# The ternary feed-forward and the routing of a two-layer kernel, joined into one unrolled stage

## The chip, the cores and the metric

The kernel runs on one NeuronCore of a Trainium2 chip. A time is the device time of one execution in microseconds; the kernel before is given by three runs, and the traces come from one further execution each that the hardware profiler recorded.

## What is computed

Inputs are x (4 x 512 tokens of 512 channels), a side input of the same shape and a condition vector for each of the four batches. There are two layers. In each, a bidirectional weighted recurrence over the side input gives a ratio (numerator over denominator, scanned forwards and backwards with a decay for each channel). What the layer's second half reads is

```
mixed = sigmoid(x) * ratio * (0.8 + 0.2 * tf)        # tf: sigmoid of the summed condition, one number a batch
layer 0: y = ternary_ffn(mixed)                      # 512 -> 2048 -> 512, ternary weights, 8-bit rounded activations
layer 1: y = mixture_of_experts(mixed)               # 32 experts, the best 4 for each token, plus a small half
x = x + y
```

The ternary feed-forward rounds each token's row to whole numbers after dividing by the row's largest magnitude, multiplies by gate and up weights, takes silu(gate) * up, normalises by the root of the mean square, rounds again and multiplies by the down weights. The routing of layer 1 takes logits = mixed @ gate_w.T, the four largest scores, and softmax weights over those four. All tokens count as 16 tiles of 128.

## The kernel before

Four stages follow one another, each a block in which the engines have instruction streams of their own and meet by semaphores; a block ends when all engines have ended.

`mix` (lines 165 to 566) runs the recurrences of both layers, 32 units of 512 channels by time steps, written out flat. `ratio_of` (line 523) writes the finished ratio of a unit into `ratio0` or `ratio1`, tiles of tokens by channels.

`bitnet` (line 569) is the ternary feed-forward. It walks over the 16 tiles in steps. Step i does the front of tile i+1 (`front_mix`, `front_amax`, `front_round`, `front_quant`, `turn_front`, `front_copy`), the four hidden chunks of 512 of tile i (`chunk`, `square`, `chunk_max` and the scalars at lines 877 to 885), and the back of tile i-1 (`b_quant` at line 861, 16 transposes at line 697, two copies back at line 749, 16 down products at line 683, the residual add at line 888). Steps 2 to 13 are a hardware loop of two steps a turn. The order within a step is written by hand for each engine, and each engine works it off in that order. GpSimd multiplies each hidden chunk by the layer-norm weight (line 797) and takes one power for each tile (line 801).

`route` (line 897) begins when `bitnet` has ended. For each tile: ScalarE takes tanh(x/2) (line 1060); VectorE multiplies it by the ratio and by the time gate `tfs` (lines 1141, 1146); TensorE transposes (line 1101), ScalarE copies back (line 1065), TensorE forms the logits (line 1108), ScalarE takes scores (lines 1070, 1071). VectorE finds the best four by a chain of 13 small instructions (lines 1167 to 1190), each of which waits for the one before; TensorE counts how many earlier tokens chose each expert (lines 1115, 1116), from which VectorE gets four places in the experts' lists. GpSimd writes the tile's token numbers to those places with four indirect transfers (line 1044). When all tiles are through, VectorE makes the table of the experts' tiles and the weights (lines 1207 to 1246), and SyncE reads the lists back (line 1021) and stores the weights (line 1025).

`experts` (line 1249) gathers rows by list, multiplies by the experts' weights and adds the results to the output; its weights are first loaded at line 1388.

Of the kernel before, what the change touches and what calls it, by code (L numbers as in the profile page):

```python
# [28 lines left out]
P = 128  # L29
# [14 lines left out]
E = 32  # L44
# [15 lines left out]
def setup(nc, A, S):  # L60

    with ExitStack() as ctx:
# [69 lines left out]
        def _(dve):  # L132
# [12 lines left out]
            for b in range(B):  # L145
                nc.vector.tensor_scalar(S["tfs"][:, b * TT:(b + 1) * TT], time[:, b:b + 1].to_broadcast([P, TT]), 0.1, 0.4,
                                        ALU.mult, ALU.add)
# [17 lines left out]
def mix(nc, A, S):  # L165

    with ExitStack() as ctx:
# [331 lines left out]
        def _(dve):  # L499
# [69 lines left out]
def bitnet(nc, A, S):  # L569


    with ExitStack() as ctx:
# [5 lines left out]

        th = sb("f_tanh", [P, C], F32)
        o = sb("f_mixed", [P, 2, C], F32)  # L580
# [13 lines left out]
        def ps(name, shape, dt):  # L594
            return ctx.enter_context(nc.psum_tensor(name, shape, dt))
# [3 lines left out]
        ps_f = ps("ps_front_T", [P, 1024], BF16)  # L599
        ps_b = [ps(f"ps_back_T{i}", [P, 1024], BF16) for i in range(2)]  # L600
        ps_y = ps("ps_down", [P, 512], F32)

        x_first = sem("b_x_first")
        x_rest = sem("b_x_rest")
        tanh = sem("b_tanh")
        scaled = sem("b_scaled")
# [32 lines left out]
        def col(ap, i):  # L639
            return ap[:, bass.ds(i, 1), :].rearrange("p a c -> p (a c)")  # L640
# [4 lines left out]
        def _(sp):  # L645
# [3 lines left out]
            sp.dma_start(S["rows"][TOKENS:TOKENS + P, :], S["zrow"][:].bitcast(F32)).then_inc(S["x_stored"], 16)  # L649
# [5 lines left out]
        def _(pe):  # L655
# [10 lines left out]
            def step(i, par, front, back, mid=True):  # L666
# [32 lines left out]
                if mid:  # L699
                    chunk(NCH - 1)  # L700
# [197 lines left out]

# [835 lines left out]
```

## Time and profile before

| | |
|---|---|
| median of three runs | 1207.49 us (1206.05 to 1211.04) |
| the profiled execution as timed | 1209.27 us |
| its span | 1207.3 us |
| mean granted TensorE clock | 0.916 of full |
| busy share PE / DVE / ACT / POOL | 81% / 65% / 58% / 52% |

PE is the tensor engine (PEld its weight loads), DVE the vector engine, ACT the scalar engine, POOL GpSimd, SP the sync engine; a q behind a name is the engine's instruction queue. The span is the time from the first to the last instruction; the timed execution has some 2 us around it. Busy shares are means over four stages with different limits, so the stages are looked at one by one below.

### The profile page before, as it was taken

To read this page: it belongs to the slowest core of one execution; us is meant where nothing else is said; L and a number is where in the kernel's file an instruction comes from. 1 tells how busy PE (TensorE), PEld (TensorE's weight loads), DVE (VectorE), ACT (ScalarE), POOL (GpSimd) and SP (SyncE) were. 2 spreads that over 40 slices of the span, in tenths; PEclk is the share of its full clock that TensorE was granted. 3 is DMA by queue.
4 is the path that set the end of the run, shared out by engine and by line. 5 is a ranking of instruction groups with operands and counts; after the bars stand their busy time and mean duration, and the time that the engine had idled before them with its cause. 6 is when DMAs were issued, how large, how long until landed. Compare 5 with 4: busy or idle time off the path is not lost.

```text
span 1207.3 us, 28009 instructions
## 1 busy us (share of the span) xinstructions
PE 972.0 (81%) x5998; PEld 791.2 (66%) x6017; DVE 788.7 (65%) x1632; ACT 694.4 (58%) x1196; POOL 626.0 (52%) x660
## 2 busy tenths in 40 slices
PE   4987788468887887766069999999898997888884
PEld 4987788434443443655058878888787886777773
DVE  6996999378888885665364564646556556555651
ACT  4989779767777775322064464545445455545641
POOL 2789798534444442477534544544544444444431
PEclk9999899889999998555579999999999999999997
DMA  6363632130000000111297567585866858867532
GB/s 205 115 209 110 220 96 71 34 116 18 17 26 17 17 18 18 71 44 44 56 332 194 108 144 208 100 217 116 213 125 175 201 124 228 198 145 190 119 53 35
DMA packets 107092, 143.33 MB, mean 119 GB/s; under 512 B 14848, under 2 KB 64384, under 8 KB 106912
## 3 DMA queue, kind: packets, MB, share of 16 engines
q1 hardware_dynamic: 86864, 98.88, 25.7%
q0 software_dynamic: 20176, 43.84, 19.1%
q8 instruction: 22, 0.36, 0.1%
q14 instruction: 30, 0.25, 0.1%
HBM read 112.22 MB, written 30.46 MB: 118 GB/s over the span
## 4 chain that ended last, share of the span: by engine, by line
PE 40%; issue 5%; DVEq 1%; DVE 1%; SPq 1%; DMA 1%; ACTq 1%; ACT 1%; POOL 0%; POOLq 0%
PE ps_e_gate L1501 4%; PE ps_rows_T L1492 4%; PE ps_e_out L1501 4%; PE ps_e_gate L1502 4%; PE ps_e_gate L1503 4%; PE ps_e_up L1501 4%; PE ps_e_up L1503 4%; PE ps_e_up L1502 4%; PE ps_e_out L1503 3%; PE ps_e_out L1502 3%; PE ps_hidden_T L1528 2%; PE ps_e_out L1505 1%; PE ps_e_out L1506 1%; DVEq L1328 1%; DMA e_stage_down<-in_L_ffn_Wd 1%
## 5 line engine op out<-in xcount | busy, mean ns | idle before, releaser
L1453 POOL DMA_INDIRECT out<-s_x,e_target x80 | 134.1, 1677 | 221.6 <-issue 148.1
L797 POOL TENSOR_TENSOR hidden_ln<-hidden,s_ln 128x512 f32<-128x512 f32 x64 | 89.9, 1406 | 130.4 <-DVE hidden L845 130.4
L1437 POOL DMA_INDIRECT s_x<-rows,e_index x81 | 94.3, 1165 | 75.4 <-POOL e_index L1434 75.4
L1501 PE MATMUL ps_e_gate<-e_gate_up_high,e_rows_T_high 128*128 x320 | 113.7, 355 | 0.0
L1595 ACT ACTIVATE s_x<-ps_e_out 128x512 f32<-128x512 f32 x80 | 47.3, 592 | 112.4 <-PE ps_e_out L1506 111.7
L1614 DVE TENSOR_TENSOR e_gate_up_low<-e_stage_gate_up,e_gate_up_high (+1 forms) x64 | 61.3, 958 | 61.0 <-ACT e_gate_up_high L1566 35.7
L1501 PE MATMUL ps_e_up<-e_gate_up_high,e_rows_T_high 128*128 x320 | 99.4, 311 | 0.2 <-DVE e_gate_up_low L1614 0.2
L1502 PE MATMUL ps_e_gate<-e_gate_up_low,e_rows_T_high 128*128 x320 | 99.5, 311 | 0.0
L1503 PE MATMUL ps_e_gate<-e_gate_up_high,e_rows_T_low 128*128 x320 | 99.4, 311 | 0.0
L1502 PE MATMUL ps_e_up<-e_gate_up_low,e_rows_T_high 128*128 x320 | 99.0, 309 | 0.0
L1503 PE MATMUL ps_e_up<-e_gate_up_high,e_rows_T_low 128*128 x320 | 98.9, 309 | 0.0
L1566 ACT ACTIVATE e_gate_up_high<-e_stage_gate_up (+1 forms) x64 | 54.0, 844 | 72.5 <-SPq L1405 39.6
L1492 PE MATMUL ps_rows_T<-s_ident,s_x 128*128 128x128 f32 x324 | 53.0, 287 | 52.7 <-issue 25.0
L1501 PE MATMUL ps_e_out<-e_down_high,e_hidden_T_high 128*128 x160 | 68.0, 425 | 27.1 <-issue 19.4
L1492 PEld LDWEIGHTS ps_rows_T<-s_ident,s_x 128*128 128x128 f32 x324 | 35.4, 142 | 82.9 <-issue 57.7
L1044 POOL DMA_INDIRECT lists<-token_of,place x64 | 65.7, 1026 | 37.2 <-issue 23.9
L334 PE MATMUL ps_den<-s_ident,forward 128*128 128x128 f32 x256 | 54.2, 295 | 33.8 <-DVE backward L521 18.4
L1625 DVE COPY e_row_weight<-s_x 128x1 f32 x81 | 12.2, 151 | 105.4 <-issue 105.3
L1643 DVE SCALAR_TENSOR_TENSOR e_hidden<-ps_e_up,e_row_weight,e_silu 128x256 f32<-128x256 f32 x80 | 38.7, 484 | 53.5 <-PE ps_e_up L1503 32.3
L671 PE MATMUL ps_gate<-s_wT,f_quant_T 128*128 128x512 bf16 x249 | 67.7, 395 | 3.0 <-ACT f_quant_T L731 2.7
L676 PE MATMUL ps_up<-s_wT,f_quant_T 128*128 128x512 bf16 x247 | 67.2, 388 | 0.8 <-issue 0.4
L334 PEld LDWEIGHTS ps_den<-s_ident,forward 128*128 128x128 f32 x256 | 40.9, 201 | 37.7 <-issue 25.8
(219 smaller groups left out, 3188.7 us busy)
## 6 DMA issues: line engine op xcount, KB each, us to landing
e_stage_gate_up<-in_L_ffn_Wg SPq DMA_DIRECT2D x32, 384.0 KB, 5.6
e_stage_gate_up<-in_L_ffn_Wu SPq DMA_DIRECT2D x32, 384.0 KB, 6.8
s_x<-in_gate_T SPq DMA_DIRECT2D x16, 512.0 KB, 5.5
s_x<-in_up_T SPq DMA_DIRECT2D x16, 512.0 KB, 5.0
s_x<-in_down_T SPq DMA_DIRECT2D x16, 512.0 KB, 5.1
e_stage_down<-in_L_ffn_Wd SPq DMA_DIRECT2D x32, 256.0 KB, 2.9
e_stage_down<-in_L_ffn_Wd SPq DMA_DIRECT2D x64, 128.0 KB, 4.5
key<-in_side_T SPq DMA_DIRECT2D x16, 256.0 KB, 5.6
```

The source lines that it names most:

```text
L334: nc.tensor.matmul(out[:, here], fwd[q][l][:, here], S["ident"][:], start=True, stop=False)
L671: last = nc.tensor.matmul(ps_gate[n % 2][:], qT[:, par, k, :], S["wT"][0][:, k, n * 512:(n + 1) * 512], start=(k == 0), stop=(k == CT - 1))
L676: last = nc.tensor.matmul(ps_up[n % 2][:], qT[:, par, k, :], S["wT"][1][:, k, n * 512:(n + 1) * 512], start=(k == 0), stop=(k == CT - 1))
L797: nc.gpsimd.tensor_tensor(hp[:, par, n * 512:(n + 1) * 512], h[:, n % 2, :], S["ln"][:, n * 512:(n + 1) * 512], ALU.mult).then_inc(hp_done, 1)
L1044: nc.gpsimd.indirect_dma_start(S["lists"], bass.IndirectOffsetOnAxis(place[par][:, k:k + 1], 0), token[par][:], None, bounds_check=P * 512 ...
L1437: nc.gpsimd.indirect_dma_start(x[:, n, :], None, S["rows"], bass.IndirectOffsetOnAxis(idx[:, n:n + 1], 0), bounds_check=TOKENS + P - 1).th ...
L1453: nc.gpsimd.indirect_dma_start(S["out"], bass.IndirectOffsetOnAxis(to[:, n:n + 1], 0), y[:, n, :], None, bounds_check=TOKENS + P - 1, oob_ ...
L1492: last = nc.tensor.transpose(ps_x[:, k * P:(k + 1) * P], x[:, n % XS, k * P:(k + 1) * P], S["ident"][:])
L1501: nc.tensor.matmul(out, lhs_hi[:, at], rhs_hi(k), start=(k == 0), stop=False)
L1502: nc.tensor.matmul(out, lhs_hi[:, at], rhs_lo(k), start=False, stop=False)
L1503: last = nc.tensor.matmul(out, lhs_lo[:, at], rhs_hi(k), start=False, stop=(k == parts - 1 and stacked is None))
L1614: last = nc.vector.tensor_tensor(lo, src, hi.bitcast(F32), ALU.subtract)
```

## The change

`bitnet` and `route` become one function, `bitnet_route`, and one block, written out flat for 20 steps. In step i the routing of tile i-2 is begun (tanh, product with the ratio, transposes, copy, logits, scores), the top-four chain of tile i-3 runs on VectorE, and the four indirect transfers of tile i-4 are issued by GpSimd between the hidden products of tile i. Steps 0 and 1 have no routing; steps 16 to 19 have no hidden chunks. The time gate is no longer multiplied into each mixed tile: `ratio_of` multiplies it into the ratio in `mix`. The mixed rows are written over the ratio tiles. The PSUM tiles of the routing lie in those of the feed-forward, with waits for each turn. The row of zeros gets a quarter of its length and is read four times over. The table work at the end is as before, on tiles that lie in `hidden_ln`.

```diff
-                nc.vector.tensor_tensor(S["ratio"][l][:, b * TT:(b + 1) * TT, ct * P:(ct + 1) * P],
-                                        rden[:, l, :].rearrange("p (n c) -> p n c", n=TT),
-                                        ps_num[u % 4][:].rearrange("p (n c) -> p n c", n=TT), ALU.mult).then_inc(ratio, 1)
+                nc.vector.scalar_tensor_tensor(out=S["ratio"][l][:, b * TT:(b + 1) * TT, ct * P:(ct + 1) * P],
+                                               in0=rden[:, l, :].rearrange("p (n c) -> p n c", n=TT), scalar=S["tfs"][:, b:b + 1],
+                                               in1=ps_num[u % 4][:].rearrange("p (n c) -> p n c", n=TT),
+                                               op0=ALU.mult, op1=ALU.mult).then_inc(ratio, 1)
...
+        ps_r, ps_l = (b[:].bitcast(F32)[:, 0:E] for b in ps_b)
+        ps_c = ps_r
+        ps_o = ps_y
+        ps_tab = ps_gate[0]
...
+        FRONT_LAG, BACK_LAG, SCATTER_LAG = 2, 3, 4
+        STEPS = TILES + SCATTER_LAG
...
         def steps(eng, step):
 
-            step(0, 0, front=True, back=False)
-            step(1, 1, front=True, back=True)
-            with eng.Fori(1, TILES // 2 - 1) as ii:
-                step(ii * 2, 0, front=True, back=True)
-                step(ii * 2 + 1, 1, front=True, back=True)
-            step(TILES - 2, 0, front=True, back=True)
-            step(TILES - 1, 1, front=False, back=True)
-            step(TILES, 0, front=False, back=True, mid=False)
+            for i in range(STEPS):
+                step(i, i % 2, i // 2, Parts(i))
...
         # tensor engine, a step after the third chunk
                         last.then_inc(q2_turned, 1)
-                if mid:
+                if on.route_front:
+                    turn_mixed(i - FRONT_LAG, par)
+                if on.mid:
                     chunk(NCH - 1)
-                if back:
+                if on.route_back:
+                    rank_of(i - BACK_LAG, 1 - par)
+                if on.back:
                     pe.wait_ge(x_done, done(j))
+                    if on.route_front:
+                        pe.wait_ge(oT_done, done(i - FRONT_LAG + 1))
                     down(0)
-                if front:
+                if on.front:
                     turn_front(i + 1, 1 - par)
-                if back:
+                if on.route_front:
+                    logits_of(i - FRONT_LAG, par)
+                if on.back:
                     down(1).then_inc(down_done, 1)
...
         # scalar engine, a step
                     chunk(1)
+                if on.route_front:
+                    mixed_tanh(i - FRONT_LAG)
                     square(0)
                     chunk(2)
                     back_copy(0)
+                if on.route_front:
+                    mixed_copy(i - FRONT_LAG)
                     front_round(i + 1, 1 - par)
...
                     front_copy(i + 1, 1 - par)
+                if on.route_front:
+                    score_of(i - FRONT_LAG, par)
                     square(3)
...
         # GpSimd, a step
+                if on.scatter:
+                    name_tokens()
+                    scatter(0)
+                    scatter(1)
+                hidden(0)
+                if on.scatter:
+                    scatter(2)
+                hidden(1)
+                if on.scatter:
+                    scatter(3)
+                hidden(2)
+                hidden(3)
...
         # vector engine: the front product and the routing's
-                link(base, 1, nc.vector.scalar_tensor_tensor(out=th[:], in0=th[:], scalar=1.0, in1=col(S["ratio"][0], i),
-                                                             op0=ALU.add, op1=ALU.mult))
-                link(base, 2, nc.vector.tensor_scalar(o[:, par, :], th[:], S["tfs"][:, bass.ds(i, 1)], None, ALU.mult))
+                nc.vector.scalar_tensor_tensor(out=col(S["ratio"][0], i), in0=th[:], scalar=1.0, in1=col(S["ratio"][0], i),
+                                               op0=ALU.add, op1=ALU.mult).then_inc(gated, 1)
...
+            def gate(r):
+                dve.wait_ge(rtanh, done(r + 1))
+                v.scalar_tensor_tensor(out=col(S["ratio"][1], r), in0=rth[:], scalar=1.0, in1=col(S["ratio"][1], r),
+                                       op0=ALU.add, op1=ALU.mult).then_inc(mixed, 1)
...
         # vector engine, a step (the parts of the feed-forward without their conditions)
+                    affine()
                     chunk(0)
+                    best()
                     front_mix(i + 1, 1 - par)
+                    best_index()
                     nc.vector.tensor_scalar(q2[:], hp[:, 1 - par, :], -ROUND, QP, ALU.add, ALU.min).then_inc(q2_done, 1)
+                    expert_of()
                     chunk(1)
+                    gate(i - FRONT_LAG)
+                    one_hot()
                     front_amax(i + 1, 1 - par)
+                    choose()
                     chunk(2)
+                    count()
                     front_quant(i + 1, 1 - par)
                     chunk_max(0)
                     chunk(3)
+                    hot_ranks()
                     chunk_max(1)
+                    ranks()
                     chunk_max(2)
+                    places()
...
                     nc.vector.scalar_tensor_tensor(out=col(S["x"], j), in0=ps_y[:], scalar=bs[:, 1 - par, 7:8],
                                                    in1=col(S["x"], j), op0=ALU.mult, op1=ALU.add).then_inc(x_done, 1)
+                if on.route_back:
+                    place_of()
```

The helpers named there hold the same instructions as the lines of `route` that they replace; `affine` to `place_of` are the 13 of the chain, in its order, each with a wait for the one before it.

## Rows read from the trace of the kernel before

**Rows 1.** Busy time by stage: from:to, length, PE, PEld, DVE, ACT, POOL (instructions), PEclk, DMA, GB/s.

```profile
0.00:237.17 237.17, 185.20 (x1542) 180.69 (x1543) 199.07 (x236) 190.80 (x294) 186.58 (x173) 0.96 0.40 131
237.17:482.08 244.91, 196.32 (x1070) 95.14 (x1088) 190.97 (x416) 176.49 (x290) 98.77 (x80) 0.93 0.10 35
482.08:598.27 116.19, 64.53 (x262) 54.72 (x262) 67.14 (x274) 25.08 (x66) 69.92 (x81) 0.52 0.14 46
598.27:1207.30 609.03, 525.92 (x3124) 460.62 (x3124) 331.50 (x706) 302.05 (x546) 270.75 (x326) 0.97 0.67 162
```

**Rows 2.** Timeline of routing (start, us, engine, line); scatter durations min/median/max, ns.

```profile
493.79 0.17 DVE L1190 SCALAR_TENSOR_TENSOR place<-rank_high,place_f 128x4 uint32<-128x4 int32 x1
495.00 1.25 POOL L1044 DMA_INDIRECT lists<-token_of,place  x1 [9.22 <-issue]
...
587.35 0.99 POOL L1044 DMA_INDIRECT lists<-token_of,place  x1 [0.89 <-POOL token_of L1039]
...
591.20 0.97 POOL L1044 DMA_INDIRECT lists<-token_of,place  x1 [0.30 <-issue]
598.27 0.39 SPq L1388 DMA_DIRECT2D e_stage_small_gate_up<-in_L_ffn_cWg  x1
...
L1044 POOL DMA_INDIRECT lists<-token_of,place x64: 967/973/1463, 495.0 to 591.2; - x64
```

**Rows 3.** Busy time of two ternary steps, between residual adds.

```profile
275.12:289.81 14.69, 12.30 (x65) 5.77 (x65) 11.83 (x27) 10.85 (x18) 6.22 (x5) 0.88 0.05 19
289.81:303.55 13.74, 12.35 (x72) 6.00 (x72) 11.80 (x28) 10.88 (x19) 6.25 (x5) 1.00 0.05 20
```

**Rows 4.** Timeline of DVE: the residual adds of tiles 0, 13, 14 and 15.

```profile
275.12 0.74 DVE L888 SCALAR_TENSOR_TENSOR s_x<-ps_down,b_scalars,s_x 128x512 f32<-128x512 f32 x1
...
458.32 0.74 DVE L888 SCALAR_TENSOR_TENSOR s_x<-ps_down,b_scalars,s_x 128x512 f32<-128x512 f32 x1
470.45 0.74 DVE L888 SCALAR_TENSOR_TENSOR s_x<-ps_down,b_scalars,s_x 128x512 f32<-128x512 f32 x1
481.33 0.75 DVE L888 SCALAR_TENSOR_TENSOR s_x<-ps_down,b_scalars,s_x 128x512 f32<-128x512 f32 x1 [7.40 <-PE ps_down L683]
```

**Rows 5.** Timeline of DVE within one ternary step.

```profile
347.43 0.68 DVE L820 SCALAR_TENSOR_TENSOR f_tanh<-f_tanh,s_ratio 128x512 f32<-128x512 f32 x1
348.26 1.26 DVE L822 TENSOR_SCALAR f_mixed<-f_tanh,s_tfs 128x512 f32<-128x512 f32 x1
349.65 1.23 DVE L861 TENSOR_SCALAR b_quant<-hidden_ln 128x2048 bf16<-128x2048 f32 x1
...
352.35 0.21 DVE L828 TENSOR_SCALAR f_scalars<-f_scalars,s_wscale 128x1 f32<-128x1 f32 x1
352.48 0.20 DVE L829 TENSOR_SCALAR f_scalars<-f_scalars,s_wscale 128x1 f32<-128x1 f32 x1
...
352.79 0.15 DVE L831 TENSOR_SCALAR f_scalars<-f_scalars 128x1 f32<-128x1 f32 x1
...
356.09 0.75 DVE L845 SCALAR_TENSOR_TENSOR hidden<-ps_up,f_scalars,silu 128x512 f32<-128x512 f32 x1 [1.24 <-ACT square_junk L744]
...
359.71 0.21 DVE L885 TENSOR_SCALAR b_scalars<-b_scalars 128x1 f32<-128x1 f32 x1
```

**Rows 6.** Timeline of ACT in the same step.

```profile
346.23 2.10 ACT L758 ACTIVATE hidden_ln<-hidden_ln,s_round,b_scalars 128x2048 f32<-128x2048 f32 x1 [0.88 <-DVE b_scalars L885]
...
352.98 0.81 ACT L725 ACTIVATE f_mixed<-f_mixed,s_round,f_scalars 128x512 f32<-128x512 f32 x1 [0.28 <-DVE f_scalars L831]
```

**Rows 7.** Groups by line: engine, operation, count, busy us, mean ns, idle before.

```profile
L527 DVE TENSOR_TENSOR s_ratio<-s_x,ps_num 128x512 f32<-128x512 f32 x32 | 21.1, 660 | 14.1 <-POOL s_x L465 14.1
```

**Rows 8.** Busy time of one tile's top-four chain; the routing's gate product by line.

```profile
575.10:579.30 4.20, 1.06 (x4) 0.93 (x4) 2.53 (x13) 0.00 (x0) 3.29 (x4) 0.50 0.02 0
L1141 DVE SCALAR_TENSOR_TENSOR r_gated<-r_tanh,s_ratio 128x512 f32<-128x512 f32 x16 | 11.0, 690 | 0.9 <-ACT r_tanh L1060 0.4
```

More of the change, by code:

```diff
@@ L143, in _ @@
             link(nc.vector.tensor_scalar(half[:], time[:], 0.5, 0.5, ALU.mult, ALU.add))
[L145 to L147 removed]
+            nc.vector.tensor_scalar(S["tfs"][:], time[:], 0.1, 0.4, ALU.mult, ALU.add)
             dve.wait_ge(decay0, 1)
@@ L605, in bitnet @@
         tanh = sem("b_tanh")
+        gated = sem("b_front_gated")
         scaled = sem("b_scaled")
@@ new lines, in bitnet_route @@
+        assert RANK == E * JT
+        rth = th
+        oT = sb("r_mixed_T", [P, CT, P], F32)
+        score = sb("score", [P, 2, E], F32)
+        top = sb("top", [P, 8], F32)
+        topi = sb("top_index", [P, 8], U32)
+        expert = sb("expert", [P, K], F32)
+        hot = sb("one_hot", [P, K, E], F32)
+        times = sb("one_hot_times", [P, K, E], F32)
+        chosen = sb("chosen", [P, TILES, E], F32)
+        before = sb("before", [P, 2, E], F32)
+        rank = sb("rank", [P, K], I32)
@@ L664, in turn_front, with turn_mixed, logits_of, rank_of @@
                 last.then_inc(q_turned, 1)
-            def step(i, par, front, back, mid=True):
+            def turn_mixed(r, par):
+                pe.wait_ge(mixed, done(r + 1))
+                pe.wait_ge(x_done, done(r + 1))
+                for k in range(CT):
+                    last = nc.tensor.transpose(ps_o[:, k * P:(k + 1) * P], col(S["ratio"][1], r)[:, k * P:(k + 1) * P], S["ident"][:])
+                last.then_inc(turned, 1)
+            def logits_of(r, par):
+                pe.wait_ge(oT_done, done(r + 1))
+                pe.wait_ge(scored, done(r))
+                pe.wait_ge(q2T_done, done(min((r + FRONT_LAG) * 2, 2 * TILES)))
+                for k in range(CT):
+                    last = nc.tensor.matmul(ps_l, oT[:, k, :], S["gate_wT"][:, k, :], start=(k == 0), stop=(k == CT - 1))
+                last.then_inc(logits, 1)
+            def rank_of(r, par):
+                pe.wait_ge(routed, done(r + 1))
+                pe.wait_ge(q2T_done, done(min((r + BACK_LAG - 1) * 2 + 1, 2 * TILES)))
+                if r:
+                    pe.wait_ge(rchain, r * LINKS - 2)
+                else:
+                    pe.wait_ge(cleared, 1)
+                nc.tensor.matmul(ps_r, S["tri"][:], col(chosen, r), start=True, stop=False)
+                nc.tensor.matmul(ps_r, S["ones"][:], before[:, par, :], start=False, stop=True).then_inc(ranked, 1)
+            def step(i, par, ii, on):
                 def chunk(n):
@@ new lines, in choose, with count @@
+                def choose():
+                    after(5, bare=False)
+                    v.tensor_reduce(col(chosen, r), hot[:].rearrange("p k e -> p e k"), AX.X, ALU.add).then_inc(routed, 1)
+                def count():
+                    dve.wait_ge(ranked, done(r))
+                    dve.wait_ge(routed, done(r + 1))
+                    if r == 0:
+                        dve.wait_ge(cleared, 1)
+                    v.scalar_tensor_tensor(out=before[:, 1 - rpar, :], in0=col(chosen, r), scalar=float(RANK),
+                                           in1=before[:, rpar, :], op0=ALU.mult, op1=ALU.add)
@@ new lines, in hot_ranks, with ranks, places @@
+                def hot_ranks():
+                    dve.wait_ge(ranked, done(r + 1))
+                    v.tensor_tensor(times[:], hot[:], ps_r.unsqueeze(1).to_broadcast([P, K, E]), ALU.mult).then_inc(rchain, 1)
+                def ranks():
+                    after(6, bare=False)
+                    with nc.allow_low_precision("one non-zero integer below 2**24 in each sum"):
+                        v.tensor_reduce(rank[:], times[:], AX.X, ALU.add).then_inc(rchain, 1)
+                def places():
+                    after(7)
+                    v.scalar_tensor_tensor(out=placef[:], in0=expert[:], scalar=float(JT), in1=rank[:],
+                                           op0=ALU.mult, op1=ALU.add)
+                    v.tensor_scalar(high[:], rank[:], 16, None, ALU.logical_shift_right).then_inc(rchain, 1)
```

559 lines of the change are left out of this document (232 added, 327 removed).

## The prediction

> **What bounds the kernel now.** I read the busy time of each engine by stage first, then the ends of the ternary steps, then one step in order of time, then routing by line and on GpSimd's queue. The chain that ended last is no help for this change: it begins at 598.7 us, in the experts stage, behind all that is edited.
>
> The stages stand one after another [rows 1]: recurrence 237.2 us, ternary feed-forward 244.9, routing 116.2, experts 609.0. In routing no compute engine is full (VectorE 67.1 of 116.2, ScalarE 25.1); what sets its pace is GpSimd's queue, which scatters four indirect writes for each tile. First scatter of the first tile at 495.00, first of the last at 587.35 [rows 2]: 92.35 / 15 = 6.16 us a tile, about 16 x 6.16 = 98.5 of the 116.2. In the ternary stage GpSimd is busy for 6.25 of 13.74 us a step [rows 3], so the scatters have room there.
>
> A ternary step is 13.74 us at full granted clock and 14.69 where the clock fell [rows 3]; from the residual add of tile 0 to that of tile 13, (458.32 - 275.12) / 13 = 14.09 on average [rows 4]. Inside [rows 5, 6]: VectorE does the mixing (0.68, then the time gate in 1.26), b_quant, a hidden chunk, and ends the front scalars at 352.94. ScalarE then rounds (352.98) and does silu, the second copy-back and the second square. VectorE's fourth hidden chunk stood 1.24 us for that square and starts at 356.09, 3.15 after the scalars' end. From there to the end of the back scalars (359.92) is VectorE's own work, 3.83 us. So the step is a ring: VectorE until the front scalars, ScalarE until the second square, VectorE until the back scalars, which release ScalarE's next rounding.
>
> **The change part by part.** The sum goes against the profiled run (span 1207.3, 1209.27 us as timed); the median of the three runs shown is 1207.49, and I apply the difference to that.
>
> *Recurrence, +1.6 us.* The ratio becomes a three-operand product that reads PSUM. Before, 660 ns [rows 7]; the nearest rows are the residual add from PSUM, 0.74 us [rows 4], and the same form without PSUM, 690 ns [rows 8]. So +0.03 to +0.09 for each of 32, some 27 of them where VectorE is the full engine (199.1 of 237.2 us busy [rows 1]): 0.8 to 2.4. Below nothing is excluded, as the form does one operation more. I take 0.06 x 27 = 1.6. One time-gate instruction for four in the setup is about -0.3, inside the error.
>
> *Ramp and steps without routing, -3.9 us.* In a step the time-gate instruction holds VectorE from 348.26, 0.15 after the mixing product, until b_quant at 349.65: 1.4 us [rows 5]. It goes. Tile 0's front loses 0.5; step 0, which has a stall of ScalarE behind it, 1.1; step 1, the full 1.4 (b_quant needs ScalarE's rounding, which ended at 348.33 [rows 6], so that does not take its place): -3.0. Step 2 has the routing's gate product (0.69 [rows 8], 0.62 net of the overlap) but none of the top-k chain: -0.8. I round down the rest.
>
> *Steps 3 to 14, +0.9 us each, +10.8.* The routing of one tile on VectorE is 13 small instructions, 2.53 us of busy time and 4.20 us from end to end when each waits for the one before [rows 8], plus the gate product. Between them now stand other instructions, so the waits for one's own result should vanish. Placed on the ring: (a) before the front scalars: best, index, expert, one-hot and gate product, by spacing of the starts 0.67 + 0.62 = 1.29, by full durations 1.63, against 1.41 removed: -0.1 to +0.2; I keep -0.33 as the low end, where the first also lose their idle gaps. (b) choose and count fall under the 1.24 us in which VectorE waits for the square: nothing; without that cover 0.4. (c) After the fourth chunk: one-hot times rank, ranks, two place operations: +0.73 to +0.89. (d) Between the back scalars and the next step's first chunk: place and affine, +0.26 to +0.38. Sum +0.66 to +1.49 on VectorE's ring. Nearest to the spaced end, because the rows of a step show small instructions 0.13 apart where nothing is waited for (352.35 and 352.48 [rows 5]): +0.9, a mean step of 15.0.
>
> The others fit under that. ScalarE: 10.88 busy a step [rows 3] + 25.08 / 16 = 1.57 a tile of routing [rows 1] = 12.5; its extra tanh and copy stand while it waits for PE's transposes. PE: 12.35 [rows 3] + routing's 64.53 / 16 = 4.03 a tile at a granted clock of 0.52 [rows 1], so 2.1 at full clock = 14.4: it fits, by little. GpSimd: 6.25 + 6.16 = 12.4, and about 1 us at a step's start, since place of the tile to scatter is VectorE's last act of the step before and the first scatter then began 1.04 us later (493.96 to 495.00 [rows 2]): 13.4. Behind the waiting scatter stands the hidden-times-weight product of chunk 0, due at 0.8 us and now at some 3.2; its first reader on VectorE comes at 7, so it costs nothing. The queue of SyncE only stores later; nobody waits for that before the experts.
>
> The Trainium skill ("SBUF - State Buffer", section "SBUF: two separate sides") speaks against this overlap: while VectorE holds the port that it shares with GpSimd, GpSimd cannot write descriptors, and a transfer of about 620 ns took about 3100 ns. The rows here: 64 scatters at 967 / 973 / 1463 ns (min, median, max) beside VectorE's gate products [rows 2], a stretch of at most 0.5 us. By rows a step is not bound by GpSimd; by the page's 3.1 us it would be an estimated 8.5 us slower on GpSimd. That result is the third rival.
>
> *Step 15, +1.2; step 16, +0.7.* Step 15 has no front part and was 12.13, step 16 was 10.88 [rows 4]. In step 15 nothing of VectorE's is removed, and ScalarE's copy (0.6) and the 0.73 come in; in step 16 the transposes of the mixed tile and the logits (some 1.6 of the 2.1 us) stand between PE's products, less what waits hid.
>
> So tile 15's residual add ends at 482.08 + 1.6 - 3.9 + 10.8 + 1.2 + 0.7 = 492.5, 10.4 later.
>
> *Routing stage, -91.7.* Behind that add only three tiles are left to scatter (13, 14, 15). Place of tile 13 follows at +0.2, its first scatter 1.04 later, two periods of 6.16 to the last tile, and 4.82 for its four (587.35 to 592.17 [rows 2]). The routing stage's first tile had its place at 493.96, 11.9 us after the stage's begin at 482.08 with nothing prepared; tile 15's should be ready no later than that after the add, and GpSimd asks for it at 0.2 + 12.3 = 12.5, so VectorE does not bind, by little. 0.2 + 1.04 + 12.32 + 4.82 = 18.4, and 6.1 from there to the first load of the experts, as before (592.17 to 598.27 [rows 2]). Sum 24.5 in place of 116.2.
>
> *Experts, 0.* Same code; the four zero-row transfers in smaller pieces stand ahead of the gathers, with 3 us until VectorE asks for the first rows.
>
> Total +10.4 - 91.7 = -81.3: 1209.27 - 81.3 = 1128.0 for the profiled run, 1207.49 - 81.3 = 1126.2 as median. I say 1126.
>
> **Rivals.**
> 1. The small instructions vanish in VectorE's idle time, and a step stays at 14.09. For: 13.74 - 11.80 = 1.94 us idle a step [rows 3]; against: only 1.24 of it stands where choose and count are. 12 x 0.9 = 10.8 less: 1115.
> 2. PE takes over. For: in routing it is busy for 64.53 / 16 = 4.03 us a tile [rows 1]; 12.35 + 4.03 = 16.4, if these products cost there what they cost here. Against: the granted clock was 0.52 there, 1.00 in most ternary steps. 12 x 1.4 = 17 more: 1143.
> 3. Slower than before: VectorE and GpSimd exclude each other, and each scatter stretches. With scatters of s us, a full GpSimd queue needs 6.25 + 6.16 + 4 (s - 0.97) a step [rows 2, 3]. The gain is gone at 15.0 + 81.3 / 12 = 21.8 us a step, so at s = 3.3 us; the longest seen is 1.46. At 1.46 GpSimd needs 14.4, and still does not bind; at 2.2 (0.97 + one b_quant of 1.23 [rows 5]), 17.3, which gives 1154. By the page's 3.1 us, as an estimate, 20.9 and 1197.
> 4. The routing does not overlap (a lag wait that holds VectorE until PE's last product, say): the 4.20 us chain stands whole in each step, +3.3 on 15.0: 1166. Against: each wait is for a result of one to two steps back.
>
> **How the numbers follow.** Forecast 0.55 (1119 to 1133), rival 1 0.17, rival 2 0.18, rival 3 0.06 (half of it beyond the old time), rival 4 0.04. The range holds the first three and their errors of 3 to 5 us: 1112 to 1148. A measurement of this kernel can tell about 0.5%, 6 us, from no change. Only rival 3's far end (0.03) is slower, 0.02 lies near no change, 0.95 is faster.
>
> **What would show it.** Right: no stage between the last residual add and the experts longer than 25 us; residual adds 14.7 to 15.3 apart from tile 2 on; scatters of 1.0 to 1.5 us within the steps; the fourth chunk still waiting for the second square, by about 1 us; the ratio product 0.68 to 0.75. Wrong: residual adds over 16 us apart, with PE full (rival 2) or with scatters over 2 us (rival 3); VectorE idle in front of a routing instruction (rival 4); an experts stage that is not 609 us.

## The result and the profile after

The changed kernel takes 1125.87 us (median of four runs, 1123.7 to 1127.48), the kernel before 1208.51 (four runs, 1206.05 to 1211.04): a ratio of 0.932, with a 95% interval of 0.930 to 0.934. The profiled execution took 1123.7 us with a span of 1122.0, 85.3 less than before; the mean granted clock is 0.956 (0.916).

Busy time by stage, which answers [rows 1]; columns are us, then busy us of PE, PEld, DVE, ACT and POOL (instructions), PE's granted clock, DMA share and GB/s:

```profile
0.00:237.00 237.00, 183.66 (x1542) 179.04 (x1543) 199.18 (x233) 190.80 (x294) 186.25 (x173) 0.97 0.39 131
237.00:489.11 252.11, 219.36 (x1299) 119.70 (x1324) 223.50 (x599) 194.44 (x350) 161.32 (x147) 0.95 0.14 51
489.11:513.27 24.16, 5.07 (x26) 3.68 (x26) 13.25 (x61) 3.42 (x6) 12.60 (x14) 0.60 0.19 44
513.27:1122.00 608.73, 526.18 (x3124) 460.97 (x3124) 332.00 (x706) 301.99 (x546) 267.79 (x326) 0.97 0.68 162
```

The joined stage lasts 252.1 us up to the end of the last residual add (the ternary stage alone lasted 244.9), what is left of routing 24.2 (116.2), the experts are unchanged. So 92.0 us went in routing, and 7 came back in the steps.

One step of the changed kernel on VectorE, which answers [rows 5] (start, us, engine, line, operation, and in brackets the idle time before it and what ended it):

```profile
404.90 0.74 DVE L1170 SCALAR_TENSOR_TENSOR s_x<-ps_down,b_scalars,s_x 128x512 f32<-128x512 f32 x1
...
407.24 1.21 DVE L1124 TENSOR_SCALAR b_quant<-hidden_ln 128x2048 bf16<-128x2048 f32 x1
...
409.70 0.28 DVE L1074 TENSOR_TENSOR one_hot<-s_iota_e,expert 128x128 f32<-128x128 f32 x1
...
412.32 1.41 DVE L1086 SCALAR_TENSOR_TENSOR before<-chosen,before 128x32 f32<-128x32 f32 x1
413.65 0.41 DVE L1026 TENSOR_SCALAR f_quant<-s_ratio 128x512 bf16<-128x512 f32 x1
413.98 0.67 DVE L1045 TENSOR_REDUCE chunk_max<-hidden_ln 128x1 f32<-128x512 f32 x1
414.58 0.73 DVE L1040 SCALAR_TENSOR_TENSOR hidden<-ps_up,f_scalars,silu 128x512 f32<-128x512 f32 x1
...
416.88 0.62 DVE L1100 SCALAR_TENSOR_TENSOR place_f<-expert,rank 128x4 f32<-128x4 f32 x1
...
419.35 0.74 DVE L1170 SCALAR_TENSOR_TENSOR s_x<-ps_down,b_scalars,s_x 128x512 f32<-128x512 f32 x1
```

GpSimd beside it:

```profile
406.57 2.01 POOL L973 DMA_INDIRECT lists<-token_of,place  x1 [2.40 <-DVE place L1108]
408.89 0.98 POOL L973 DMA_INDIRECT lists<-token_of,place  x1 [0.30 <-issue]
409.89 1.28 POOL L960 TENSOR_TENSOR hidden_ln<-hidden,s_ln 128x512 f32<-128x512 f32 x1
411.34 1.02 POOL L973 DMA_INDIRECT lists<-token_of,place  x1 [0.17 <-issue]
412.38 1.29 POOL L960 TENSOR_TENSOR hidden_ln<-hidden,s_ln 128x512 f32<-128x512 f32 x1
```

The step is 14.45 us, and VectorE shows no idle gap worth the name. But the running count (`before`, 32 numbers a row) is in the record for 1.41 us: it starts at 412.32, GpSimd's product of chunk 1 at 412.38, and both end at 413.7. That is a wait, shown as work. In the first step with a top-four chain no scatter delays GpSimd, and the waits lie elsewhere:

```profile
290.25 2.12 DVE L1124 TENSOR_SCALAR b_quant<-hidden_ln 128x2048 bf16<-128x2048 f32 x1
...
293.63 1.36 DVE L1074 TENSOR_TENSOR one_hot<-s_iota_e,expert 128x128 f32<-128x128 f32 x1
...
297.32 0.18 DVE L1086 SCALAR_TENSOR_TENSOR before<-chosen,before 128x32 f32<-128x32 f32 x1
...
299.54 0.75 DVE L1040 SCALAR_TENSOR_TENSOR hidden<-ps_up,f_scalars,silu 128x512 f32<-128x512 f32 x1 [1.12 <-ACT square_junk L896]
```

Here the count is 0.18, while b_quant and the one-hot comparison are 0.9 and 1.1 longer than in the step above; the step took 15.79 (287.99 to 303.78). Reductions of one operand (0.67) and instructions that read PSUM (0.73 to 0.75) are the same in both.

### The profile page after: what moved, and what is told of

The parts are those of the page before. It is cut to its first block, busy times and chain, and to the rows that moved or that the text cites. A ratio compares the mean times of both kernels' runs of the same rounds, so it can differ in the third digit from the quotient of the medians.

```text
span 1122.0 us, 27070 instructions
## 1 busy us (share of the span) xinstructions
PE 934.3 (83%) x5991; PEld 763.4 (68%) x6017; DVE 767.9 (68%) x1597; ACT 690.7 (62%) x1196; POOL 628.0 (56%) x660
## 4 chain that ended last, share of the span: by engine, by line
PE 41%; issue 6%; DVEq 2%; DVE 2%; SPq 1%; DMA 1%; ACT 1%; ACTq 0%; POOL 0%; POOLq 0%
PE ps_e_gate L1486 4%; PE ps_rows_T L1477 4%; PE ps_e_gate L1488 4%; PE ps_e_gate L1487 4%; PE ps_e_out L1486 4%; PE ps_e_up L1486 4%; PE ps_e_up L1487 4%; PE ps_e_up L1488 4%; PE ps_e_out L1488 3%; PE ps_e_out L1487 3%; PE ps_hidden_T L1513 2%; PE ps_e_out L1490 2%; PE ps_e_out L1491 1%; DVEq L1312 1%; DMA e_stage_down<-in_L_ffn_Wd 1%
## 5 line engine op out<-in xcount | busy, mean ns | idle before, releaser
L973 POOL DMA_INDIRECT lists<-token_of,place x64 | 78.2, 1222 | 49.8 <-DVE place L1108 34.1
L960 POOL TENSOR_TENSOR hidden_ln<-hidden,s_ln 128x512 f32<-128x512 f32 x64 | 83.6, 1318 | 39.9 <-DVE hidden L1040 24.3
```

What stands on the lines that cost most here:

```text
L960: nc.gpsimd.tensor_tensor(hp[:, par, n * 512:(n + 1) * 512], h[:, n % 2, :], S["ln"][:, n * 512:(n + 1) * 512], ALU.mult).then_inc(hp_done, 1)
L973: nc.gpsimd.indirect_dma_start(S["lists"], bass.IndirectOffsetOnAxis(place[par][:, k:k + 1], 0), token[par][:], None, bounds_check=P * 512 ...
```

## The experiments

**How much is the time gate, how much the joining?** `e1_gate_in_mix` is the kernel before with the time gate moved and nothing else: the ratio products in `mix` are the change's, routing's gate loses its second product, and the ternary front becomes

```diff
-                link(base, 1, nc.vector.scalar_tensor_tensor(out=th[:], in0=th[:], scalar=1.0, in1=col(S["ratio"][0], i),
+                link(base, 1, nc.vector.scalar_tensor_tensor(out=o[:, par, :], in0=th[:], scalar=1.0, in1=col(S["ratio"][0], i),
                                                              op0=ALU.add, op1=ALU.mult))
-                link(base, 2, nc.vector.tensor_scalar(o[:, par, :], th[:], S["tfs"][:, bass.ds(i, 1)], None, ALU.mult))
```

> The kernel before with one part of the change alone: the mix multiplies the time gate into both ratios, and the instruction that did it is gone from the ternary front and from the routing's gate; the stages stay one behind the other. Theory by the prediction's step (what is removed is gained): tile 0's front 0.5, step 0 1.1, fourteen steps at 1.41, about 21 us, so 1187. Rival, read from the changed kernel (VectorE waits for GpSimd's product inside whichever two-operand or converting instruction meets it): the removed instruction took 1.26 to 1.38 us only because it met GpSimd's product of chunk 0 (0.49 at 242.90, where GpSimd was idle), and b_quant behind it now meets it, as in the changed kernel at 262.92 (2.20), 276.39 (1.96) and 290.25 (2.12) where it had 1.23. Then b_quant is 1.9 to 2.2 here, a step is 13.84 (the changed kernel's from 274.15 to 287.99) less its gate product of 0.6 = 13.2 against 13.73 to 13.96 undisturbed before, and the gain about 0.5 + 0.5 + 14 x 0.6 = 9 us: 1199. The ends of the recurrence: the prediction adds 1.6 us, the changed kernel shows 237.0 against 237.17.

Measured 1195.58 (ratio 0.990, 0.988 to 0.992), a gain of about 12 us where the prediction's step gives 21. Span 1196.0. In one of its steps, VectorE's b_quant and the start of PE's transposes (timeline), and the busy time of that step:

```profile
278.82 1.77 DVE L861 TENSOR_SCALAR b_quant<-hidden_ln 128x2048 bf16<-128x2048 f32 x1 [0.44 <-ACT hidden_ln L759]
...
280.73 1.06 PE L698 MATMUL ps_back_T<-s_identb,b_quant 128*128 128x128 bf16 x16 [1.58 <-DVE b_quant L861]
```

```profile
276.38:289.64 13.26, 11.62 (x68) 5.64 (x68) 11.07 (x26) 10.81 (x18) 6.23 (x5) 1.00 0.06 22
```

b_quant, 1.23 in [rows 5], is 1.77 to 1.96 in the steps here: it has taken over the wait that the removed instruction stood in. That instruction's 1.26 was 0.49 of work: tile 0's, in the trace of before, met nothing on GpSimd, whose first hidden product starts at 251.91.

```profile
242.90 0.49 DVE L822 TENSOR_SCALAR f_mixed<-f_tanh,s_tfs 128x512 f32<-128x512 f32 x1
```

Undisturbed steps fell from 13.78 (mean of nine) to 13.26 (mean of thirteen): 0.52, not 1.41.

Four of before's thirteen steps, 14.69 to 14.88, had lost about 1.0 each to the clock, and none did here. The trace of before, PE in one of the four steps and in the step after it, then busy time and granted clock (the last but two column) in the first:

```profile
308.64 1.89 PE L697 MATMUL ps_back_T<-s_identb,b_quant 128*128 128x128 bf16 x16 [2.25 <-DVE b_quant L861]
...
323.34 1.06 PE L697 MATMUL ps_back_T<-s_identb,b_quant 128*128 128x128 bf16 x16 [1.47 <-DVE b_quant L861]
```

```profile
308.00:310.00 2.00, 1.36 (x14) 1.37 (x14) 1.93 (x5) 0.21 (x1) 0.77 (x1) 0.63 0.00 0
310.00:312.00 2.00, 2.00 (x10) 0.94 (x9) 1.74 (x6) 1.51 (x2) 1.00 (x2) 0.51 0.00 0
```

PE had stood 2.25 us for b_quant when its clock fell to half (1.2 of 2.4 GHz). Before had eight such waits of 2.15 to 2.25, and the clock fell behind four of them; in the same steps it did not fall behind the shorter ones (up to 1.90), nor behind the 1.58 to 1.69 read in e1 and the 0.65 of the changed kernel. That is no limit, though: ahead of tile 0's residual add PE waits 1.62 to 1.63 for ScalarE's copy of the front, and there the clock fell in the changed kernel (0.55 and 0.60 from 258 to 262) and in e1, and did not in before and e2. In the steps the removal gave back 4 us, and of the 85.3 about 11 belong to the time gate (spans 1207.3 and 1196.0, one trace each) and 74 to the joining.

**Can the count be moved out of the way?** `e2_count_late`:

```diff
-                    pe.wait_ge(rchain, r * LINKS - 2)
+                    pe.wait_ge(placed, done(r))
...
-                if on.route_back:
-                    count()
                 if on.front:
                     front_quant(i + 1, 1 - par)
...
                 if on.route_back:
+                    count()
                     place_of()
```

> The changed kernel with one VectorE instruction moved: the running count of chosen rows (1.41 us in a step, 0.19 where GpSimd is idle) goes from behind the third hidden chunk to the end of the step, just ahead of the places, where GpSimd is idle. Theory 1 (VectorE's ring binds and the 1.22 us of the count's stretch stand on it): a step of 14.45 - 1.2 = 13.2, 11 steps, 1126 - 13 = 1113. Theory 2 (the fourth chunk waits for the second square anyway, which ended at 414.34 with the chunk at 414.58): the chunk's wait for the square is back with about 1 us and a step is 14.2 to 14.3: 1123 to 1124. Theory 3 (the stretch belongs to GpSimd's product, not to the count, and the next instruction that uses the same port takes it over): f_quant, 0.41 now, lasts about 1.4 and ends when the product of chunk 1 ends; a step stays within 0.15 of 14.45: 1124 to 1126.

Measured 1125.81 (0.931 to 0.935): no change, a step of 14.43.

```profile
403.62 0.74 DVE L1168 SCALAR_TENSOR_TENSOR s_x<-ps_down,b_scalars,s_x 128x512 f32<-128x512 f32 x1
404.28 0.18 DVE L1086 SCALAR_TENSOR_TENSOR before<-chosen,before 128x32 f32<-128x32 f32 x1
...
411.13 1.64 DVE L1026 TENSOR_SCALAR f_quant<-s_ratio 128x512 bf16<-128x512 f32 x1
```

Theory 3: the count is 0.18, f_quant behind it now 1.64. The wait belongs to the meeting, not to the instruction.

**Does the order on GpSimd, which is not full, matter?** `e3_hidden_first` puts each hidden product ahead of a scatter:

```diff
+                hidden(0)
                 if on.scatter:
                     name_tokens()
                     scatter(0)
-                    scatter(1)
-                hidden(0)
...
```

> The changed kernel with another order on GpSimd alone: in each step the hidden product of a chunk first and one scatter behind it (product 0, scatter 0, product 1, scatter 1, product 2, scatter 2, product 3, power, scatter 3), in place of two scatters ahead of product 0. GpSimd has room either way (12.4 of 14.45 us). By the prediction's model, in which the order on an engine that does not bind costs nothing: a step of 14.45, 1126. Theory (what meets what decides): the products fall back to the times of the step without scatters (289.62, 293.25, 297.54, 300.44 in the step from 287.99 to 303.78, which took 15.79), so b_quant is about 2.1 and one_hot about 1.4 in every step, both ahead of the front scalars, while the count is 0.19; a step of 15.6 to 15.9, 11 steps of +1.2 to 1.4: 1139 to 1141.

Measured 1131.71 (0.935 to 0.940), a step of 14.90: it matters, but by a third of what I expected. b_quant is 2.12 in every step as expected, but the comparison only 0.28, because the token copy and scatter 0, now between the products, delayed product 1 past it. In the step from 409.43 to 424.33, GpSimd's products 1 and 2, ScalarE's second square and VectorE's fourth chunk:

```profile
416.17 1.28 POOL L960 TENSOR_TENSOR hidden_ln<-hidden,s_ln 128x512 f32<-128x512 f32 x1
...
418.66 1.29 POOL L960 TENSOR_TENSOR hidden_ln<-hidden,s_ln 128x512 f32<-128x512 f32 x1
...
419.07 0.62 ACT L896 ACTIVATE square_junk<-hidden 128x512 bf16<-128x512 f32 x1
419.59 0.20 ACT L896 ACTIVATION_READ_ACCUMULATOR square_junk<-hidden 128x1 f32 x1
...
419.98 0.75 DVE L1041 SCALAR_TENSOR_TENSOR hidden<-ps_up,f_scalars,silu 128x512 f32<-128x512 f32 x1 [1.11 <-POOL hidden_ln L960]
```

The trace puts the fourth chunk's wait of 1.11 down to the GpSimd product that ended last, product 2 (419.95). But in the kernel that chunk waits for product 1, which had ended at 417.45, and for the second square, which ended at 419.79. So it is the square again: the front scalars end 0.91 later behind the longer b_quant, and everything up to the fourth chunk moves with them. From the fourth chunk to the next residual add the step is 0.42 shorter than the changed kernel's, mostly because the first place instruction takes 0.26 in place of 0.62.

**The tail.** `e4_place_ahead`:

```diff
+                if on.route_back and not on.mid:
+                    place_of()
                 if on.back:
                     dve.wait_ge(down_done, done(j + 1))
...
-                if on.route_back:
+                if on.route_back and on.mid:
                     place_of()
```

> The changed kernel with the place of tile 13 taken ahead of the last residual add on VectorE (it stood ready at 484.77 and waited behind the add until 489.03). By a tail that GpSimd's queue alone sets: all of 4.1 us, 1122. Theory: tile 13's four scatters move to about 485.9, but tile 14's places come at 493.3 less 0.1 as before, so tile 14's first scatter stands at 494.2 to 494.4 in place of 495.94 and the last of all ends 1.6 us earlier: the experts' first load at 511.6 to 511.8 in place of 513.27, 1124.2.

Measured 1126.58: no difference in time. The trace shows what the second theory said: tile 14's first scatter at 494.79, 6.3 us behind the last residual add where it had been 7.6, and the experts' first load at 511.83, 23.4 behind it where it had been 24.9. The experts then took 613.2 us where the changed kernel took 608.7, so 1.5 us can't be seen in the time.

**Two limits side by side.** The fourth chunk stood 0.24 us behind the second square (414.34). `e5_pool_pairs` moves GpSimd's product of chunk 1 ahead of scatter 2, `e9_square_only` the second square on ScalarE, `e6_pairs_square` does both, and `e7_places_gap` also moves the places:

```diff
                 hidden(0)
+                hidden(1)
                 if on.scatter:
                     scatter(2)
-                hidden(1)
...
                     back_copy(0)
+                if on.mid:
+                    square(1)
                 if on.route_front:
                     mixed_copy(i - FRONT_LAG)
...
+                    if on.route_back:
+                        places()
+                    dve.wait_ge(chain, base + 3)
```

> The changed kernel with one swap on GpSimd: scatter 2 and the hidden product of chunk 1 change places, so that the product starts at about 411.3 of the step read (it stood at 412.38) and ends at about 412.6, beside VectorE's small scalars and its third hidden chunk, which read one operand or PSUM. Moving the count did not help (f_quant took the 1.2 us over), so here the product goes. The count should last 0.2 to 0.5 in place of 1.41 and f_quant 0.4. Theory 1 (the second square ends at 414.34 in any case and the fourth chunk stood only 0.24 behind it): the fourth chunk waits for the square again, by about 1 us, and a step is 14.2 to 14.3: 1123 to 1124. Theory 2 (VectorE's port waits alone set the step): 13.3 to 13.5: 1114 to 1115.

> The changed kernel with one move on ScalarE: the square of chunk 1, whose input is ready at 409.2, goes from behind the second copy-back (413.62) to behind the first (410.3), ahead of the copy of the mixed tile and of the rounding. Theory 1 (two limits side by side, VectorE's stretched count and the second square, 0.24 apart): the square ends near 411.1, VectorE still comes to the fourth chunk at 414.6 because of the count's 1.41, and a step stays at 14.3 to 14.5: 1124 to 1126. Rival (the square sets the step, as in the kernel before, and the count only fills its wait): about 1 us a step goes: 1115.

> Both together: GpSimd's product of chunk 1 ahead of scatter 2, and the second square ahead of the mixed tile's copy. If the two limits stand side by side, neither alone gives more than 0.25 us a step and both together give about 1: a step of 13.4 to 13.7, where PE is the next (13.49 busy in a step of 14.45): 11 steps of -0.75 to -1.05, 1114 to 1118. If only one of them were the limit, this is no faster than that one alone.

> As the last, and the two place instructions (0.62 where GpSimd's product of chunk 3 runs, 0.15 else) go behind that product, into VectorE's wait for its own result among the back scalars, and in the tail the place of tile 13 stands ahead of the last residual add (1.6 us less in the trace of that experiment alone, though not in its time). If VectorE's own work still sets the step: another 0.5 to 0.6 a step, 13.0, and 1.6: 1108. If PE is full by now (13.49 busy): nothing more in a step, only the tail: 1113 to 1116.

Measured: 1124.59 (0.930 to 0.932) for e5, 1129.32 (0.932 to 0.936) for e9, 1153.74 for e6, 1153.1 for e7. The first fence is e5's timeline, the second e9's, the third e6's, the fourth e6's busy time:

```profile
416.10 0.75 DVE L1039 SCALAR_TENSOR_TENSOR hidden<-ps_up,f_scalars,silu 128x512 f32<-128x512 f32 x1 [1.11 <-ACT square_junk L896]
```

```profile
409.00 1.64 DVE L1075 TENSOR_TENSOR one_hot<-s_iota_e,expert 128x128 f32<-128x128 f32 x1
```

```profile
392.27 2.84 DVE L1074 TENSOR_TENSOR one_hot<-s_iota_e,expert 128x128 f32<-128x128 f32 x1
...
392.46 2.50 POOL L961 TENSOR_TENSOR hidden_ln<-hidden,s_ln 128x512 f32<-128x512 f32 x2
...
396.92 0.41 PE L779 MATMUL ps_back_T<-chosen,s_tri 128*128 128x32 f32 x2 [2.12 <-DVE chosen L1079]
```

```profile
398.00:400.00 2.00, 2.00 (x6) 0.72 (x5) 2.00 (x5) 1.47 (x3) 1.73 (x2) 0.50 0.01 0
```

e5 is theory 1: without the count's wait (it lasts 0.18) the square's is back, 1.11, and the step stays at 14.50. In e9 the square was out of the way, but the comparison met product 0 and took 1.64: a step of 14.69. e6's forecast (1114 to 1118) was wrong: the comparison waited for both products, 2.84; PE stood 2.12 to 2.14 for the chosen rows in ten steps, and its clock fell to half behind seven of these waits: steps of 15.9 where it did not fall, 17.6 in most where it did. e7, forecast at 1108 to 1116, does the same.

`e10_hot_ahead` and `e11_hot_places` exchange the comparison with the gate product, in e6 and in e7:

```diff
+                if on.route_back:
+                    one_hot()
                 if on.route_front:
                     gate(i - FRONT_LAG)
-                if on.route_back:
-                    one_hot()
```

> The slow kernel of the last group (GpSimd's products of chunks 0 and 1 together, second square ahead) with two VectorE instructions exchanged: the one-hot comparison goes ahead of the mixed tile's gate product. In the slow kernel the comparison started at 392.27, GpSimd's two products at 392.46, and it lasted 2.84 us, until both had ended; behind it PE stood 2.12 us for the chosen rows, and its clock was 0.50 from 398 to 400. Theory (nothing but this meeting made the slow kernel slow): the comparison is back at 0.28, VectorE comes to the gate product about 0.5 us before GpSimd starts, PE's wait for the chosen rows is under 1 us with the clock at 1.00 throughout, and the two moves then give what they were made for: a step of 13.4 to 13.7 with PE full, 1113 to 1117. Rival 1 (the meeting moves on: the gate product, which reads two operands, takes the wait of both products): 15.5 to 16 a step, 1140 or more. Rival 2 (the moves on GpSimd and ScalarE are slow by themselves): 1150 as before.

> The same exchange in the version that also has the two place instructions among the back scalars and tile 13's place ahead of the last residual add. If PE is full at 13.5 a step: as the other, less at most 1.6 in the tail: 1112 to 1116. If VectorE's work still sets the step: 0.5 less a step, 1108 to 1111. If the gate product meets both products: over 1140.

Measured 1170.51 and 1168.84, slower still: rival 1, with steps of 16.7 to 19.6 where it said 15.5 to 16. In e10:

```profile
397.11 0.28 DVE L1074 TENSOR_TENSOR one_hot<-s_iota_e,expert 128x128 f32<-128x128 f32 x1
397.31 3.63 DVE L1030 SCALAR_TENSOR_TENSOR s_ratio<-f_tanh,s_ratio 128x512 f32<-128x512 f32 x1
...
397.88 2.50 POOL L961 TENSOR_TENSOR hidden_ln<-hidden,s_ln 128x512 f32<-128x512 f32 x2
```

The gate product is recorded 0.57 us ahead of GpSimd's products and still ends 0.56 behind them: by these records nearly all of its 0.68 of work was done after they had ended. PE stood 3.3 us for it in eleven steps, and its clock fell behind nine of these waits; the steps of 16.7 are the other two. Reordering VectorE passes the wait on. So in the last two GpSimd waits for VectorE; `e13_spread` is e7 with that wait, and with scatter 3 behind the power:

```diff
                     scatter(1)
+                if on.route_back and on.mid:
+                    pool.wait_ge(rchain, (i - BACK_LAG) * LINKS + 5)
                 hidden(0)
```

> The slow kernel with GpSimd's products 0 and 1 together and the second square ahead (1153.7), and one wait more: before the product of chunk 0 GpSimd waits until VectorE's one-hot comparison of that step has ended. Exchanging the comparison with the gate product did not help, the gate product then lasted 3.63, though it had started 0.59 before GpSimd's products; so here GpSimd holds back. Theory (the meeting with GpSimd's two products is the whole of the loss): the comparison lasts 0.28 in every step, PE's wait for the chosen rows falls from 2.12 to under 1 us, the granted clock stays 1.00 in the steps, and a step falls from 15.9 and 17.6 to 13.5 to 14.6 (the upper end if VectorE's third maximum now waits for GpSimd's product of chunk 2, which stands behind scatters 2 and 3): 1114 to 1128. Rival (the two moves cost by themselves, or the wait makes GpSimd late for everything): over 15.5 a step, 1140 and more.

> As that, with the two place instructions among the back scalars, tile 13's place ahead of the last residual add, and scatter 3 behind the power, so that the products of chunks 2 and 3 are not held by it. Theory: no two-operand instruction of VectorE meets a product except the count with the end of product 1 (0.25 us at most); a step is what PE needs, 13.3 to 13.8, and the last tile's tail 1.6 less: 1110 to 1116, faster than the changed kernel by about 1%. Rival 1: one of the others (place, f_quant, gate) meets a product and takes 1.2 us: 14.5, 1124. Rival 2: GpSimd, now with its four products inside 6 us, is late for a maximum in each step: 14.5 and more.

Measured 1123.11 (0.928 to 0.932) for e12, e6 plus this one wait: 31 us back, which shows that the meeting, with the falls of the clock behind it, was the whole of e6's loss. Its step is 14.61, with VectorE waiting 1.27 us for product 2, the upper end that was expected. e13 takes 1108.91 (1106.13 to 1110.22; ratio 0.918, 0.916 to 0.920), 1.5% under the changed kernel by the two ratios (0.918 / 0.932) and 1.1 us under the 1110 to 1116 that were expected. Busy time of one of its steps, and three of VectorE's two-operand instructions in it:

```profile
394.17:407.68 13.51, 13.26 (x83) 7.61 (x84) 12.70 (x41) 11.83 (x23) 11.07 (x11) 1.00 0.12 40
```

```profile
399.14 0.28 DVE L1077 TENSOR_TENSOR one_hot<-s_iota_e,expert 128x128 f32<-128x128 f32 x1
...
401.76 0.30 DVE L1089 SCALAR_TENSOR_TENSOR before<-chosen,before 128x32 f32<-128x32 f32 x1
...
406.85 0.15 DVE L1103 SCALAR_TENSOR_TENSOR place_f<-expert,rank 128x4 f32<-128x4 f32 x1
```

None of these waits for more than about 0.1 us, the mixing and the gate product last 0.67 and 0.68, and PE's timeline of the steps from 300 to 461 shows no wait at all (the changed kernel's shows 0.65 and 0.26 in nearly every step): at 13.51 a step PE is the limit. Against e1's 13.26 without any routing in the step, the routing now costs 0.25 a step; in the changed kernel it costs 14.44 - 13.26 = 1.18.

## Why the prediction came out, step by step

| term | predicted | in the traces |
|---|---|---|
| recurrence | +1.6 | -0.2 |
| to tile 0's residual add | -3.0 | -0.8 |
| step 2 | -0.8 (with the ramp, -3.9) | -0.25 |
| steps 3 to 14 | +10.8 | +5.6 (174.66 against 12 x 14.09) |
| steps 15 and 16 | +1.9 | +2.1 and +0.6 |
| routing behind the last add | -91.7 | -92.0 |
| experts | 0 | -0.3 |
| sum | -81.3 | -85.3 |

The time came out because the large term did; that the median lies 0.1 us from the forecast is luck, as the sum is 4.0 us off, and the smaller terms missed by up to 5.2 us, some high and some low. The tail was read from GpSimd's queue, and GpSimd's queue set it. The tail's timeline (place of tile 13, first and last scatter, first load of the experts), which answers [rows 2]:

```profile
489.03 0.15 DVE L1108 SCALAR_TENSOR_TENSOR place<-rank_high,place_f 128x4 uint32<-128x4 int32 x1
...
490.03 0.99 POOL L973 DMA_INDIRECT lists<-token_of,place  x1 [5.38 <-DVE place L1108]
...
506.18 0.97 POOL L973 DMA_INDIRECT lists<-token_of,place  x1 [0.30 <-issue]
...
513.27 0.39 SPq L1372 DMA_DIRECT2D e_stage_small_gate_up<-in_L_ffn_cWg  x1
```

Place to first scatter 1.00 (1.04 taken), last scatter's end to the first load 6.1 (6.1), a tile's four scatters 5.91 (490.03 to 495.94; 6.16 taken), and the places of tiles 14 and 15 stood ready 1.6 and 2.9 us before GpSimd came to them.

The term that failed is the removed time gate, "-3.0" in the ramp. The prediction took 1.26 us from [rows 5] as what the instruction costs, and 1.41 with the gap, while the same instruction of tile 0 had 0.49. It weighed the shared port in one direction only, GpSimd waiting for VectorE (rival 3); in [rows 5] it was VectorE that waited. Hence e1's 0.52 a step, and in the ramp, where b_quant lasts 2.20 in place of 1.23, part of the -0.8 where -3.0 stood. Another part is the clock, which fell in this trace and not in that of before: e2 has the same code up to tile 0's add, its clock did not fall there, and it takes 35.96 us from the end of the recurrence to that add, where before takes 37.95 and the changed kernel 37.15. That is -2.0, still 1.0 short.

The ring itself held. Its three legs, from the residual add to the end of the front scalars, on to the fourth chunk, and on to the next add, are 6.83, 3.15 and 3.75 in the step of [rows 5], and 6.49, 3.19 and 4.77 in the changed kernel's step shown above. The "+0.9 a step" stood against a base of 14.09 that held the four falls of the clock. It came out as 14.44 - 14.09 = +0.35 in eleven steps and 1.7 in step 3; against the undisturbed 13.78 it is +0.66, the low end of the prediction's own +0.66 to +1.49, and the other 0.31 are the falls, which the prediction had kept. How the 0.66 splits depends on the base: with e1's step it is 0.52 won and 1.18 paid, where the prediction had 1.41 and 2.3, two errors of opposite sign. In the steps with scatters, though, b_quant is back at 1.21, since the scatters hold GpSimd's product 0 until it has ended (409.89); there the wait stands in the count and in the first place instruction (0.62, against 0.15 where GpSimd is idle).

Some of the signs named were wrong too. The residual adds are 14.44 apart, not 14.7 to 15.3; one scatter in four takes 2.01, not 1.5 at most; and the fourth chunk no longer waited for the square by about 1 us: the count's wait filled that time, and e5 brought it back.

The recurrence: the ratio product is 720 ns in the mean as predicted (660 before [rows 7]), but the stage ends at 234.8 to 240.0 in the thirteen traces of kernels that have it, 237.3 in the mean, against 237.17: 1.6 us lies inside that scatter, so it is neither shown nor excluded. Step 15 cost 0.9 more than predicted; its comparison lasts 1.62 in the trace.

Of the rivals, PE taking over (2) did not happen in this kernel, where PE waits 0.65 for b_quant; it is the limit in e13, but at 13.5 a step, not at 16.4. Rival 3's stretch is there, 2.01 us for one scatter of four beside b_quant, but no engine is seen waiting for it in the step read; what it shifts on GpSimd was not tried by itself. What stays open is why the comparison goes free in the changed kernel and in e5 and waits in e6 and e9, with GpSimd's product recorded 0.19 to 0.20 us behind its start in all four.

## What to carry over

Before an instruction's duration is booked as a gain, look for the same instruction where its neighbour engine stands idle: if it is shorter there, the rest is a wait, and the wait can pass to the next instruction of the same kind, as it did in e1, e2 and e10. When work is moved beside other work, list which pairs on VectorE and GpSimd will meet, and let the engine with room wait by a semaphore, rather than trust an order that holds by 0.2 us. Check what a longer idle time of PE does to its clock in the same trace.

## What the runs showed of the hardware

VectorE's instructions with two operands in SBUF, its conversions from f32 to bf16 and the removed time-gate product (one tile as operand, f32) are drawn out while GpSimd multiplies two SBUF tiles: the count from 0.18 to 1.41, the time gate from 0.49 to 1.26, f_quant from 0.42 to 1.64, b_quant from 1.23 to 2.12, the comparison from 0.28 to 2.84 with two products, the gate product from 0.68 to 3.63. Nothing of it is shown as idle time. The Trainium skill ("SBUF — State Buffer", section "Who interferes with whom") says that a VectorE instruction with two SBUF inputs contends with a GpSimd instruction that reads SBUF, and one with a single SBUF input outside the 2-port modes does not; the traces agree, with reductions at 0.67 to 0.69 and PSUM readers at 0.73 to 0.75 throughout. The conversions and the time gate read one tile and do wait; in which mode they ran the traces do not show.

The Trainium skill ("SBUF — State Buffer", section "SBUF: two separate sides") says that whichever starts first has the pair for its whole instruction. By recorded starts the traces agree in one place and not in another: in the changed kernel VectorE's product at 289.49 lasted its usual 0.67, and GpSimd's at 289.62 took 1.68, against 1.28 in the step shown first; but e10's gate product, 0.57 ahead, waited for both products. A recorded start does not show when an engine takes the pair, so these runs leave the rule open.

PE's clock fell to half behind four of eight waits of 2.15 to 2.25 us (before), seven of ten of 2.12 to 2.14 (e6) and nine of eleven of 3.3 (e10), and behind a wait of 1.62 to 1.63 ahead of tile 0's add in five of the seven traces that have it (before, the changed kernel, e1 to e5). What decides between the two outcomes these runs do not show.
